# Writing the first sine of each unit straight into its accumulator, in a sine-attention kernel on one core

### Which function is being tuned?

```python
def ffn(x):                                   # ahead of it a layer norm
    return jnp.tanh(((x @ W1) @ W2) @ W3 + bias)

def attn(x):                                  # q, k, v: (B, H, L, 8); FREQS = [31, 37, 41, 43, 47]
    sim = jnp.einsum('bhid,bhjd->bhij', q, k) / sqrt(8) / (abs(temperature) + 0.1)
    scores = 0
    for fi, freq in enumerate(FREQS):
        scores += alpha[h, fi] * jnp.sin(2 * pi * sim / freq + phi[h, fi])
    w = jax.nn.sigmoid(scores)
    w = w / (jnp.sum(w, axis=-1, keepdims=True) + 1e-10)
    out = jnp.einsum('bhij,bhjd->bhid', w, v) @ Wo.T + bo
    return layernorm(out) * gamma + beta

x = x + 0.5 * ffn(layernorm(x))
x = x + attn(layernorm(x))
x = x + 0.5 * ffn(layernorm(x))
```

### Which lines change?

ScalarE writes the sines of the first frequency of a pair straight into `acc` of its two units, after the products that read the old contents of these units (`b_pv`, a wait that VectorE held before). All additions then read `acc` and one slot of the ring and write `acc`. The ring of 6 slots holds only the other four frequencies, and a slot is free as soon as its one addition is done.

```diff
-        SET_SIZES = [BANKS_SET] * (BLOCKS_HALF // BANKS_SET - 1) + ([2, 2] if BLOCKS_HALF % BANKS_SET else [BANKS_SET])
+        def set_sizes():
+            sizes, ring_at = [], 0
+            for pair in range(PAIRS_HALF):
+                left = 2 * BLOCKS
+                while left:
+                    n = min(BANKS_SET, left)
+                    sizes.append(n)
+                    left -= n
+                left = 2 * (NF - 1) * BLOCKS
+                while left:
+                    to_end = SINS * BLOCKS - ring_at
+                    n = min(BANKS_SET, left, to_end)
+                    if min(left, to_end) == BANKS_SET + 1:
+                        n = 2
+                    sizes.append(n)
+                    left -= n
+                    ring_at = (ring_at + n) % (SINS * BLOCKS)
+            return sizes
+
+        SET_SIZES = set_sizes()
...
+        def ring_place(m):
+            return added(m) - 1
+
         def freed(m):
-            return added(m + 2 if order()[m][1] == 0 else m)
+            return added(m)
 
         def slot_freed(m):
-            if m >= SINS:
-                return freed(m - SINS)
-            return freed(max(k for k in range(SINES_HALF) if k % SINS == m % SINS)) - ADDS_HALF
+            n = ring_place(m)
+            if n >= SINS:
+                return n - SINS + 1
+            return max(k for k in range(ADDS_HALF) if k % SINS == n % SINS) + 1 - ADDS_HALF
...
+            def first_use(b, half, pair):
+                if isinstance(b, int) and b == 0 and half == 0:
+                    if pair == 1:
+                        act.wait_ge(b_scratch, 1)
+                    if pair == 2:
+                        act.wait_ge(b_cst, IMAGE_CONSTS * 16)
+                        act.wait_ge(b_first, FIRST_DMAS * 16)
+                    if pair == 3:
+                        for r in range(FIRST):
+                            act.wait_ge(f_stx[r], 16)
+                act.wait_ge(b_pv, b * NQ + (half - 1) * QPH + 2 * pair // G + 1 + PV_CREDIT)
+
             def sines(b, half):
                 for s in range(SETS_HALF):
                     n = b * SETS_ROW + half * SETS_HALF + s
                     lo, hi = SET_AT[s], SET_AT[s + 1]
-                    begun = [m for m in range(SINES_HALF) if lo <= BLOCKS * m < hi]
-                    if begun:
-                        act.wait_ge(b_fma, b * ADDS_ROW + half * ADDS_HALF + max(slot_freed(m) for m in begun) + SINE_CREDIT)
+                    pair, at = lo // PAIR_BLOCKS, lo % PAIR_BLOCKS
+                    bank = (s % SETS) * BANKS_SET
+                    if at < 2 * BLOCKS:
+                        if at == 0:
+                            first_use(b, half, pair)
+                        to = acc[:, 2 * pair:2 * pair + 2, :].rearrange("p u (t l) -> p (u t) l", l=L)[:, at:at + hi - lo, :]
+                    else:
+                        begun = [m for m in range(SINES_HALF) if lo <= BLOCKS * m < hi]
+                        if begun:
+                            act.wait_ge(b_fma, b * ADDS_ROW + half * ADDS_HALF + max(slot_freed(m) for m in begun) + SINE_CREDIT)
+                        place = (pair * 2 * (NF - 1) * BLOCKS + at - 2 * BLOCKS) % (SINS * BLOCKS)
+                        to = ring[:, place:place + hi - lo, :]
                     act.wait_ge(b_t, n + 1)
-                    bank, at = (s % SETS) * BANKS_SET, lo % (SINS * BLOCKS)
-                    act.activation(ring[:, at:at + hi - lo, :], ps[:, bank:bank + hi - lo, :],
-                                   ACT.Sin, scale=-TWO_PI_DOWN).then_inc(b_sin, 1)
+                    act.activation(to, ps[:, bank:bank + hi - lo, :], ACT.Sin, scale=-TWO_PI_DOWN).then_inc(b_sin, 1)
...
                     if f == 0:
                         continue
-                    if f == 1:
-                        dve.wait_ge(b_pv, b * NQ + q - QPH + 1 + PV_CREDIT)
-                        before = sins[:, (m - 2) % SINS, :]
-                    else:
+                    if f > 1:
                         dve.wait_ge(b_fma, base + added(m) - 2)
-                        before = acc[:, unit, :]
-                    ins = nc.vector.scalar_tensor_tensor(out=acc[:, unit, :], in0=before, scalar=ratio[:, h, f - 1:f],
-                                                         in1=sins[:, m % SINS, :], op0=ALU.mult, op1=ALU.add)
+                    ins = nc.vector.scalar_tensor_tensor(out=acc[:, unit, :], in0=acc[:, unit, :], scalar=ratio[:, h, f - 1:f],
+                                                         in1=sins[:, ring_place(m) % SINS, :], op0=ALU.mult, op1=ALU.add)
                     ins.then_inc(b_fma, 1)
```

More of the change, by code:

```diff
@@ L214, in build @@
         s_setup = sem("query_key_weights_copied")
+        b_scratch = sem("b_setup_scratch_read")
         s_brow = sem("bias_rows_split")
@@ L1470, in first_half @@
                         copy_pv(b - 1, 1)
-                    if first and m == 4:
+                    if first and m == 0:
                         dve.wait_ge(x_k, 2)
                         dve.wait_ge(x_q, NF)
+                        dve.sem_inc(b_scratch, 1)
+                    if first and m == 4:
                         copy_values(0, 0, BK_A)
```

### Where does the old version spend its time?

The page is one execution under the profiler, slowest core; times in us unless marked ns, Lnnn a source line. Parts: engine busy times, 40 slices in busy tenths (PEclk is TensorE's granted clock), DMA queues, the critical chain, the costliest instruction groups (busy, mean ns, idle before and its releaser), DMA issues.

```text
span 3040.1 us, 31325 instructions
## 1 busy us (share of the span) xinstructions
PE 2140.6 (70%) x8457; PEld 1083.9 (36%) x8457; DVE 2740.4 (90%) x2402; ACT 2905.9 (96%) x2092; POOL 254.4 (8%) x371
## 2 busy tenths in 40 slices
PE   3676777777676777776777677777676777766763
PEld 2333333433333433333433333433333433333331
DVE  5999999999999999899999989989999998889884
ACT  2899999999999999999999999999999999999994
POOL 3010101000010010101000010010100100010000
PEclk7999998998999999899999989989999998999996
DMA  4464455544555544555544555544556544555320
GB/s 115 113 131 96 108 111 130 118 96 101 113 111 123 124 91 106 111 104 134 108 99 109 113 111 126 114 88 102 123 108 135 105 91 100 116 119 125 76 64 20
DMA packets 101112, 325.88 MB, mean 107 GB/s; under 512 B 38219, under 2 KB 39378, under 8 KB 78546
## 3 DMA queue, kind: packets, MB, share of 16 engines
q1 hardware_dynamic: 71938, 240.80, 32.8%
q0 software_dynamic: 28704, 84.44, 16.2%
q10 hardware_dynamic: 432, 0.20, 0.0%
HBM read 216.22 MB, written 103.55 MB: 105 GB/s over the span
## 4 chain that ended last, share of the span: by engine, by line
ACT 55%; issue 23%; DVE 15%; PE 5%; SPq 1%; ACTq 1%; DMA 1%; DVEq 0%; POOL 0%; POOLq 0%
ACT sins L1075 39%; DVE acc L1457 14%; ACT acc L1084 12%; PE ps L742 2%; PE ps L750 2%; ACT L1084 1%; ACT L1075 1%; SPq L466 1%; ACTq L1073 1%; ACT hc L1090 0%; ACT wa L1097 0%; DMA kt<-k_image 0%; DVE v_s L1314 0%; ACTq L1072 0%; PE ps L664 0%
## 5 line engine op out<-in xcount | busy, mean ns | idle before, releaser
L1075 ACT ACTIVATE sins<-ps 128x1536 f32<-128x1536 f32 (+1 forms) x1728 | 2313.2, 1495 | 38.9 <-DVE acc L1457 28.6
L742 PE MATMUL ps<-qt,kt 128*128 128x512 f32 x5120 | 1676.7, 437 | 566.8 <-ACT sins L1075 513.9
L1457 DVE SCALAR_TENSOR_TENSOR acc<-acc,ratio,sins 128x2048 f32<-128x2048 f32 x768 | 1753.3, 2346 | 0.0
L742 PEld LDWEIGHTS ps<-qt,kt 128*128 128x128 f32 x5120 | 846.9, 192 | 1295.8 <-ACT sins L1075 1153.1
L1457 DVE SCALAR_TENSOR_TENSOR acc<-sins,ratio 128x2048 f32<-128x2048 f32 x256 | 591.5, 2341 | 51.0 <-ACT sins L1075 51.0
L750 PE MATMUL ps<-acc,v_s 128*32 128x512 f32 x2296 | 330.9, 681 | 290.6 <-ACT acc L1084 290.2
L1084 ACT ACTIVATE acc<-acc,alpha_s 128x2048 f32<-128x2048 f32 x256 | 490.9, 1991 | 0.4
L750 PEld LDWEIGHTS ps<-acc,v_s 128*32 128x32 f32 x2296 | 55.8, 118 | 547.5 <-ACT acc L1084 431.8
L984 POOL DMA_DIRECT2D q_image<-q_hi x60 | 34.7, 579 | 1383.8 <-DMA kt<-k_image 1331.9
L987 POOL DMA_DIRECT2D k_image<-k_sp x180 | 100.3, 565 | 3.9 <-issue 3.9
L1007 POOL TENSOR_TENSOR rs<-var,mhalf 128x8 f32<-128x8 f32 x17 | 28.2, 1659 | 734.5 <-DVE var L1145 734.5
(11 more groups left out here) (145 smaller groups left out, 740.3 us busy)
## 6 DMA issues: line engine op xcount, KB each, us to landing
qt<-q_image SPq DMA_DIRECT2D x504, 320.0 KB, 5.9
q_image<-q_hi POOLq DMA_DIRECT2D x60, 640.0 KB, 12.2
kt<-k_image SPq DMA_DIRECT2D x252, 128.0 KB, 6.8
k_image<-k_sp POOLq DMA_DIRECT2D x192, 128.0 KB, 15.6
q_image<-q_lo POOLq DMA_DIRECT2D x30, 640.0 KB, 13.1
oT_scratch<-o_sb SPq DMA_DIRECT2D x256, 16.0 KB
hc<-oT_scratch SPq DMA_DIRECT2D x16, 256.0 KB, 2.7
xc<-x_scratch SPq DMA_DIRECT2D x16, 256.0 KB, 2.8
```

Of the source, the lines that this page charges most:

```text
L742: mm = nc.tensor.matmul(ps[:, (s % SETS) * BANKS_SET + i, :], kt[:, slot, a, P * kb:P * (kb + 1)], qt[:, slot, f, :], start=True, stop=True)
L1075: act.activation(ring[:, at:at + hi - lo, :], ps[:, bank:bank + hi - lo, :], ACT.Sin, scale=-TWO_PI_DOWN).then_inc(b_sin, 1)
L1457: ins = nc.vector.scalar_tensor_tensor(out=acc[:, unit, :], in0=before, scalar=ratio[:, h, f - 1:f], in1=sins[:, m % SINS, :], op0=ALU.mul ...
```

### How fast was the old version?

| what | value |
|---|---|
| time, median of 3 runs | 3045.74 us (3044.34 to 3045.94) |
| profiled execution, its own time | 3041.86 us |
| span of its profile | 3040.1 us |
| ScalarE (ACT) busy | 2905.9 us (96%) |
| VectorE (DVE) busy | 2740.4 us (90%) |
| TensorE (PE) busy | 2140.6 us (70%), mean granted clock 0.923 |
| sines (L1075) | 1728 instructions, 2313.2 us busy, mean 1495 ns; idle before them 38.9 us, of it 28.6 us until an addition of VectorE |
| angle matmuls (L742) | 5120 instructions, 1676.7 us busy; idle before them 566.8 us, of it 513.9 us until a sine |
| additions (L1457) | 768 and 256 instructions, 1753.3 and 591.5 us busy, mean 2346 and 2341 ns |

### What did the forecast say?

The prediction took ScalarE, busy for 96% of the span, to bound the kernel. It summed 3045.7 - 29 (waits removed) + 5 (more sets) + 61 (refills) = 3083 us, range 3055 to 3100.

### Did it help?

New time over old: 1.0137, so slower.

| kernel | median | runs |
|---|---|---|
| before | 3045.04 us | 4, from 3042.01 to 3045.94 |
| changed | 3085.52 us | 4, from 3084.73 to 3088.86 |

The changed kernel takes 1.0137 times as long, 95% interval 1.0119 to 1.0154. Its profiled execution took 3085.5 us, with a span of 3083.7 us and a mean granted TensorE clock of 0.924 (0.923 before).

A forecast was written before the change was run, and what follows sets the result against it.

The forecast's parts named there:

- The refill: TensorE's three-bank refill behind a two-bank set: angles ready at 1.15 us, small sine through at 0.91 us, 61 us in all.
- The count and the mechanism: A 3 follows a 2 at 256 places; TensorE may refill only when the set before the small one has ended.
- a 2 behind a 2 comes out even: Two-bank sets in a row on ScalarE: almost no waiting, from 3.8 us of idle time in 52 small sets.
- The waits for VectorE: ScalarE's idle time until an addition frees a ring slot, 28.6 us: the change removes it, at most 29 us gained.
- The fixed cost of a set: Each ScalarE set costs some 0.05 us beside its columns, so 96 more sets are 5 us.
- The way to the other side: TensorE's refill keeps up after a small set, leaving -29 + 5: 3022 us; chance 0.09 for faster by over 0.2%.
- the step of the forecast that gave the ring these waits as its gain: Ring slots no longer hold first sines, so ScalarE can run further ahead: at most 29 us gained.
- its own step on the refills: ScalarE stands still 0.24 us wherever a 3 follows a 2, at 256 places: 61 us lost.

### Why was the prediction right, and which of its terms were too small?

The change writes the first sine of each unit straight into its accumulator, which cuts the angles into 57 sets per half in place of 54, with 11 sets of 2 banks in place of 2. The kernel went from 3045.0 to 3085.5 us, 1.0137 times the time before (interval 1.0119 to 1.0154). The forecast was 3083 us. Delays are counted here from start to start: the distance between the starts of two sines, less the distance where nothing is waited for (1.330 us behind a sine of 3 banks, 0.922 us behind one of 2).

**The main cause: a set of 3 banks behind a set of 2.** TensorE may refill the other three banks only when the sine before the small one has ended, and three matmuls take longer than a sine of 2 banks lasts. At the 256 places the small set took 1.229 us from start to start, where 0.922 us is the undisturbed distance; that adds up to 78 us. Two runs show it, on a second chip where the kernel before took 3043.3 us. With one matmul left out of each of these refills, and all sets, sines and writes kept, the changed kernel took 3035.9 us, 50 us less. With the same sets put in an order that halves these places it took 3062.6 us, 23 us less, with all work done. And the kernel before with only its sets cut in this way, nothing else changed, took 3078.8 us, which is nearly all of the loss.

**The refill, right in kind and short in size.** The forecast had the angles ready 1.15 us after the small sine's start, so 0.24 us of delay at each of 256 places, 61 us. The count and the mechanism held. That a 2 behind a 2 comes out even, as the forecast had it, is nearly so: it was 0.04 us late in the mean, at 64 places. The trace of the changed kernel has, in the median, 0.12 us until the earlier sine ends, 0.05 us until TensorE starts, 0.96 us for the three matmuls and 0.04 us until the sine starts, 1.17 us in all; the 0.04 us had been left out. The distance itself is 1.185 us in the median and over 1.32 us in a tenth of the places, since the earlier sine ends later or TensorE starts later in some of them, and in 8 the refill ran at least in part at half clock (7 us of the 78; three matmuls take 1.64 us at a granted clock of 0.5, for 0.96 us at 1.0). So the mean delay is 1.229 - 0.922 = 0.31 us, and the term 78 us.

**The waits for VectorE, called at most 29 us, were worth 44 us.** The forecast took the 28.6 us of idle time that the page put down to VectorE as the ceiling. From start to start these waits had delayed the sines by 45.6 us, and 1.2 us were left after the change. The idle column begins at the end of the previous sine's record, and a record lasts longer than the undisturbed distance: those ahead of the 104 waits took 1.50 us in the mean, 0.17 us more than 1.330 us, and 104 x 0.17 = 18 us covers the 17 us between the two figures. The same holds for the loss: the page of the changed kernel shows 37.8 + 16.5 = 54 us of idle time before its sines (of it 32 us put down to angle matmuls, in which only stretches of over 0.15 us are counted), for about 97 us of delay by TensorE from start to start. The page "Perfetto Trace Analysis" of the Trainium skill, section "Per-engine timelines", says that the reported end of a ScalarE instruction is when all its bytes are acknowledged as written; sines that start 0.13 us before the record ahead of them ends, in the median of the changed kernel's undisturbed ones, agree with that.

**The fixed cost of a set, called 0.05 us, was 0.106 us.** The forecast had 5 us for 96 more sets; distances of 1.330 and 0.922 us for 3 and 2 banks give 10 us. The page "ScalarE: Activation LUTs" of the Trainium skill, section "What ACT_TABLE_LOAD costs", gives 186 ns and 0.833 ns per column for an ACTIVATE with immediate scale and bias, and an overlap of 93 ns between two; an estimate from it is 1.37 and 0.95 us from start to start. The measured 1.33 and 0.92 us are a little less, and they decide.

**The sum came within 3 us partly by luck, because its errors went both ways.** Forecast: -29 + 5 + 61 = +37 us. By the starts: -44 + 10 + 78, and 4 us less of other delays, +39 us. Measured: +40.5 us.

**The way to the other side, 3022 us if the refill kept up, didn't happen,** since the refill doesn't keep up. The run that shortened it to two matmuls came to 3036 us, with 18 us of delay left at these places and 29 us of TensorE's delays elsewhere.

**What the forecast didn't see: the two terms aren't independent.** The kernel before with only its sets cut into 57, and its ring as it was, took 3078.8 us, and its sines waited only 3.3 us for VectorE. A slower ScalarE lets VectorE catch up, so these waits vanish with the old ring too, and beside this cut the new use of the ring gains nothing that can be measured. So the step of the forecast that gave the ring these waits as its gain doesn't hold beside its own step on the refills. With 57 sets in both and the refills behind small sets shortened by one matmul in both, the old ring took 3062.3 us and the new one 3035.9 us: 26 us are the ring's worth where ScalarE isn't held up by refills.

### What carries over to other kernels?

With two buffer sets in flight, a refill is hidden by the one instruction that runs meanwhile. When a change of layout makes some instructions smaller, look at each place where a small one stands in front of a large refill: the price is overlap + hand-over + refill - small instruction, times the number of places. Here that is 0.12 + 0.05 + 0.96 + 0.04 - 0.92 = 0.25 us by the medians and 0.31 us in the mean, and in all nearly eight times the cost of the added instructions. Putting small ones side by side gave back 23 us of 40. Before counting on a removed wait, ask whether another slowdown of the same change would have removed it anyway, and read the size of waits from start to start, not from the idle column.

### What did the runs show of the hardware?

- Sines from PSUM to SBUF with 3 and 2 banks follow each other at 1.330 and 0.922 us; in the changed kernel with the shorter refills their records last about 1.46 and 1.03 us where nothing is waited for, so they overlap by 0.13 and 0.10 us.
- From the end of a sine's record to the start of TensorE's refill it takes 0.05 us, and from the modelled end of the last matmul to the start of the next sine 0.04 us, in the median of 256 places.
- Fewer matmuls didn't leave TensorE quicker: with 256 of 5120 angle matmuls left out the mean granted clock was 0.908 (0.924 with all of them in the changed kernel), and 0.906 beside 0.921 with the old ring. What brings the clock down there wasn't tested. It costs time here where a refill falls into such a stretch: three angle matmuls took 0.96 us at a granted clock of 1.0 (2.4 GHz) and 1.64 us at 0.5 (1.2 GHz), in the median of the changed kernel's refills (only 6 ran wholly at 0.5).
